# Attention weights of a graph network loaded on ScalarE's DMA queue, with their preparation in another chain

## What was changed

The attention layers' four weight loads (W0, a0, W3, a3; each a in one strided transfer of two columns) are issued by ScalarE on its own DMA queue. SyncE issues x0, x1, edges0, x2, edges1, ..., edges7 and then the other weights. ScalarE runs one Exp ahead of the wait for the weights, and scales a (four columns, `a_four`) before the product in place of scaling the product afterwards; so each matrix needs one matmul of four columns and one copy. The two matrices have their own PSUM bank and semaphores. The column with 1 - SLOPE is now squared with that factor in it, and `NORM_LIMIT` goes from 8 to 5. In later rounds SyncE's loads and stores come from the same pipeline function as the other engines' work, in nearly the same order. `WIDE` equals `SLOTS`, so buffers and the order of the units stay. `z_put` and `z_taken` are split into semaphores by kind of layer.

```diff
-NORM_LIMIT = 8.0
+NORM_LIMIT = 5.0
+WIDE = 8
+SP_LAG = 8
 # SyncE
+            def load_first(k):
+                sp.dma_start(edges[:, k]..., adj_v[k]).then_inc(edges_loaded[k], 16)
+
             for k in range(SLOTS):
                 sp.dma_start(xin[:, k]..., x_v[k]).then_inc(x_loaded[k], 16)
-                if k == 0:
-                    for i, (w, a) in enumerate(((w0, a0), (w3, a3))):
-                        sp.dma_start(w_gat[i][:, 0:D], w).then_inc(gat_loaded, 16)
-                        sp.dma_start(a_gat[i][:, 0:1], a[0:D, :]).then_inc(gat_loaded, 16)
-                        sp.dma_start(a_gat[i][:, 1:2], a[D:2 * D, :]).then_inc(gat_loaded, 16)
-                sp.dma_start(edges[:, k]..., adj_v[k]).then_inc(edges_loaded[k], 16)
-                if k == 3:
-                    for r, m in enumerate((m0, m1, m2, m3)):
-                        sp.dma_start(a_rel[:, r:r + 1], m...).then_inc(loaded, 16)
+                if 1 <= k <= SLOTS:
+                    load_first(k - 1)
+            load_first(SLOTS - 1)
+            for r, m in enumerate((m0, m1, m2, m3)):
+                sp.dma_start(a_rel[:, r:r + 1], m...).then_inc(loaded, 16)
             sp.dma_start(w_rel[:, :, :], ...).then_inc(loaded, 16)
             sp.dma_start(bias[:, :], ...).then_inc(loaded, 16)
...
+            pipeline([(load_x, SP_LAG, FIRST), (load_edges, SP_LAG, FIRST), (store, SP_LAG + 1, LAST)])
 # ScalarE
+            for i, (w, a) in enumerate(((w0, a0), (w3, a3))):
+                act.dma_start(w_gat[i][:, 0:D], w).then_inc(gat_loaded[i], 16)
+                act.dma_start(a_gat[i][:, :], a.rearrange("(c p) o -> p (c o)", c=2),
+                              allow_slow_non_contiguous=True).then_inc(gat_loaded[i], 16)
             act.wait_ge(ident_ready, 7)
-            act.wait_ge(wT_done, 2)
-            for i in range(2):
-                last = act.activation(w_gatT[i][:, :], ps_w[:, i * D:(i + 1) * D], ACT.Copy)
-            last.then_inc(wT_ready, 1)
-            act.wait_ge(wa_done, 2)
-            act.activation(norms[:, :], ps_w[:, 256:260], ACT.Square).then_inc(norms_ready, 1)
+            act.activation(junk[:, 0:1], ones[:, :], ACT.Exp)
             for i in range(2):
-                act.activation(w_gat[i][:, D:D + 1], ps_w[:, 257 + 2 * i:258 + 2 * i], ACT.Copy)
-                act.activation(w_gat[i][:, D + 1:D + 2], ps_w[:, 256 + 2 * i:257 + 2 * i], ACT.Copy, scale=1 - SLOPE)
-                act.activation(w_gat[i][:, D + 2:D + 3], ps_w[:, 257 + 2 * i:258 + 2 * i], ACT.Copy, scale=SLOPE - 1)
-                last = act.activation(w_gat[i][:, D + 3:D + 4], ps_w[:, 257 + 2 * i:258 + 2 * i], ACT.Copy, scale=SLOPE)
-            last.then_inc(constants, 1)
+                act.wait_ge(gat_loaded[i], GAT_WEIGHTS)
+                act.activation(a_four[i][:, 0:1], a_gat[i][:, 1:2], ACT.Copy)
+                act.activation(a_four[i][:, 1:2], a_gat[i][:, 0:1], ACT.Copy, scale=1 - SLOPE)
+                act.activation(a_four[i][:, 2:3], a_gat[i][:, 1:2], ACT.Copy, scale=SLOPE - 1)
+                act.activation(a_four[i][:, 3:4], a_gat[i][:, 1:2], ACT.Copy, scale=SLOPE).then_inc(a_scaled, 1)
+                act.wait_ge(wT_done, i + 1)
+                act.activation(w_gatT[i][:, :], ps_w[i][:, 0:D], ACT.Copy).then_inc(wT_ready, 1)
+            for i in range(2):
+                act.wait_ge(wa_done, i + 1)
+                act.activation(w_gat[i][:, D:D + 4], ps_w[i][:, 256:260], ACT.Copy).then_inc(constants, 1)
+            for i in range(2):
+                last = act.activation(norms[:, 2 * i:2 * i + 2], ps_w[i][:, 256:258], ACT.Square)
+            last.then_inc(norms_ready, 1)
 # TensorE
-            pe.wait_ge(gat_loaded, GAT_WEIGHTS)
             for i in range(2):
-                pe.transpose(ps_w[:, i * D:(i + 1) * D], w_gat[i][:, 0:D], ident[:, :]).then_inc(wT_done, 1)
-            pe.wait_ge(wT_ready, 1)
+                pe.wait_ge(gat_loaded[i], GAT_WEIGHTS)
+                pe.transpose(ps_w[i][:, 0:D], w_gat[i][:, 0:D], ident[:, :]).then_inc(wT_done, 1)
             for i in range(2):
-                pe.matmul(ps_w[:, 256 + 2 * i:258 + 2 * i], w_gatT[i][:, :], a_gat[i][:, :],
-                          start=True, stop=True).then_inc(wa_done, 1)
-            pe.wait_ge(constants, 1)
+                pe.wait_ge(wT_ready, i + 1)
+                pe.wait_ge(a_scaled, i + 1)
+                pe.matmul(ps_w[i][:, 256:260], w_gatT[i][:, :], a_four[i][:, :], start=True,
+                          stop=True).then_inc(wa_done, 1)
+            pe.wait_ge(constants, 2)
```

More of the change, by code:

```diff
@@ L29 @@
 NOT_LAST, FIRST, LAST = (0, 1, 2), (0,), (3,)
-ORDER = [(layer, rnd * SLOTS + k) for rnd in range(ROUNDS) for layer in range(4) for k in range(SLOTS)]
+ORDER = [(layer, first + k) for first in range(0, B, WIDE) for layer in range(4) for k in range(WIDE)]
 UNIT = {unit: n for n, unit in enumerate(ORDER)}
@@ L62, in pipeline @@
 def pipeline(stages):
-    for s in range(len(ORDER) + LAG_MAX):
+    for s in range(len(ORDER) + max(LAG_MAX, SP_LAG + 1)):
         for stage, lag, layers in stages:
@@ L106, in gat_stack @@
         a_gat = [sb("a_gat0", [P, 2]), sb("a_gat3", [P, 2])]
+        a_four = [sb("a_four0", [P, 4]), sb("a_four3", [P, 4])]
         a_rel = sb("a_rel", [P, R])
@@ L115, in gat_stack @@
         xin = sb("xin", [P, SLOTS, T, D])
-        x1 = sb("x1", [P, SLOTS, T, D])
+        x1 = sb("x1", [P, WIDE, T, D])
         edges = sb("edges", [P, SLOTS, T, N], i32)
-        absent = sb("absent", [P, SLOTS, T, N], bf16)
+        absent = sb("absent", [P, WIDE, T, N], bf16)
         h = sb("h", [P, SLOTS, T, 1 + D])
@@ L133, in gat_stack @@
         val = sb("val", [P, SLOTS, T, D + 3])
-        edgesT = sb("edgesT", [P, SLOTS, T, N])
+        edgesT = sb("edgesT", [P, WIDE, T, N])
         upper = sb("upper", [P, 4, T, N])
@@ L190, in gat_stack @@
         ps_o = bank[4][:, 0:T * D].rearrange("p (t d) -> p t d", t=T)
-        ps_w = bank[6][:, :]
+        ps_w = [bank[6], bank[7]]
         ps_rel = bank[5][:, 0:N].bitcast(bf16).rearrange("p (t n) -> p t n", t=T)
@@ L237, in gat_stack @@
         v_ready = sem("v_ready")
-        z_put = sem("z_put")
+        scores_put = sem("scores_put")
+        gathered = sem("gathered")
+        rows_put = sem("rows_put")
         r_ready = sem("r_ready")
-        z_taken = sem("z_taken")
+        scores_taken = sem("scores_taken")
+        rows_taken = sem("rows_taken")
         mh_ready = sem("mh_ready")
@@ L255, in gat_stack @@
         flag_ready = sem("flag_ready")
-        gat_loaded = sem("gat_loaded")
+        gat_loaded = [sem("gat0_loaded"), sem("gat3_loaded")]
+        a_scaled = sem("a_scaled")
         loaded = sem("loaded")
@@ L273, in gat_stack @@
         G = len(STEPS)
-        GAT_WEIGHTS = 6 * 16
+        GAT_WEIGHTS = 2 * 16
         WEIGHTS = (R + 2) * 16
@@ L280, in _ @@
         def _(sp):
+            def load_first(k):
+                sp.dma_start(edges[:, k].rearrange("p t n -> p (t n)"), adj_v[k]).then_inc(edges_loaded[k], 16)
             for k in range(SLOTS):
                 sp.dma_start(xin[:, k].rearrange("p t d -> p (t d)"), x_v[k]).then_inc(x_loaded[k], 16)
-                if k == 0:
-                    for i, (w, a) in enumerate(((w0, a0), (w3, a3))):
-                        sp.dma_start(w_gat[i][:, 0:D], w).then_inc(gat_loaded, 16)
-                        sp.dma_start(a_gat[i][:, 0:1], a[0:D, :]).then_inc(gat_loaded, 16)
-                        sp.dma_start(a_gat[i][:, 1:2], a[D:2 * D, :]).then_inc(gat_loaded, 16)
@@ L289, in _ @@
-                sp.dma_start(edges[:, k].rearrange("p t n -> p (t n)"), adj_v[k]).then_inc(edges_loaded[k], 16)
-                if k == 3:
-                    for r, m in enumerate((m0, m1, m2, m3)):
-                        sp.dma_start(a_rel[:, r:r + 1], m.rearrange("(p o) -> p o", o=1)).then_inc(loaded, 16)
+                if 1 <= k <= SLOTS:
+                    load_first(k - 1)
+            load_first(SLOTS - 1)
+            for r, m in enumerate((m0, m1, m2, m3)):
+                sp.dma_start(a_rel[:, r:r + 1], m.rearrange("(p o) -> p o", o=1)).then_inc(loaded, 16)
@@ L293, in _, with load_x @@
             sp.dma_start(w_rel[:, :, :], w2.rearrange("r i o -> i r o")).then_inc(loaded, 16)
             sp.dma_start(bias[:, :], b2.rearrange("(o d) -> o d", o=1).to_broadcast([P, D])).then_inc(loaded, 16)
-            def load(g):
+            def load_x(n, layer, g):
                 k = g % SLOTS
[L299 to L302, removed]
@@ L304, in store @@
-            def store(g):
-                k = g % SLOTS
-                sp.wait_ge(result_ready, nth(LAST, UNIT[3, g]))
-                sp.dma_start(out_v[g], result[:, k].rearrange("p t d -> p (t d)")).then_inc(stored[k], 16)
[L310 to L315, removed]
+                if g + SLOTS < B:
+                    sp.wait_ge(o_taken, nth(NOT_LAST, n))
```

(108 more changed lines are left out.)

## What the kernel has to compute

```python
h = relu(layernorm(x))
# layer 0: Wh = h @ W; s1 = Wh @ a[:128]; s2 = Wh @ a[128:]
#          e = leaky_relu(s1[:, None] + s2[None, :], 0.2); e = where(adj > 0, e, -9e15)
#          out = softmax(e) @ Wh
x = x + L0(h, adj, W0, a0)
h = relu(layernorm(x))
# layer 1: e_r = leaky_relu((h * a_r) @ h.T), picked by adj == r; out = softmax(e) @ h
x = x + L1(h, adj, m0, m1, m2, m3)
h = relu(layernorm(x))
# layer 2: sum over r of (adj == r) @ h @ weight[r], + bias
x = x + L2(h, adj, weight, bias)
h = relu(layernorm(x))
# layer 3: as layer 0 with W3, a3, then elu
x = x + L3(h, adj, W3, a3)
```

## Where the time went without the edit

| | |
|---|---|
| time, median of 3 | 312.04 us (311.93 to 312.7) |
| profiled execution, own time | 311.94 us |
| its span in the profile | 310.1 us |
| TensorE busy | 287.2 us (93%) |
| VectorE busy | 270.9 us (87%) |
| ScalarE busy | 262.0 us (84%) |
| GpSimd busy | 230.8 us (74%) |
| mean DMA rate | 57 GB/s |
| edges load, issue to landing | 3.6 us (median) |
| x load, issue to landing | 2.6 us (median) |

### One profiled run, no edit

One profiled execution on the slowest core, in us unless ns is written; L12 is line 12 of the kernel. 1 busy time (PEld: TensorE's weight loads), 2 busy tenths in 40 slices (PEclk: granted clock), 3 DMA queues, 4 the chain that ended last, 5 costly groups with the idle time before them and its releaser, 6 DMA issues.

```text
span 310.1 us, 8197 instructions
## 1 busy us (share of the span) xinstructions
PE 287.2 (93%) x2314; PEld 263.1 (85%) x2314; DVE 270.9 (87%) x1355; ACT 262.0 (84%) x877; POOL 230.8 (74%) x363
## 2 busy tenths in 40 slices
PE   0699999999999999899999999899999999989991
PEld 0589887899979988799988988799997998879991
DVE  1679999979999999987999999987899999987776
ACT  1697898878999799887999789887899879987893
POOL 3877686699985778689986787679988587678910
PEclk9999999999999999999999999999999999999997
DMA  4925330000011850000011471000011100000003
GB/s 108 276 86 181 126 103 2 0 1 3 19 52 52 266 162 0 2 2 2 3 52 54 140 254 51 0 3 0 2 38 51 54 3 0 1 3 0 2 28 115
DMA packets 15983, 17.80 MB, mean 57 GB/s; under 512 B 2752, under 2 KB 11840, under 8 KB 15936
## 3 DMA queue, kind: packets, MB, share of 16 engines
q1 hardware_dynamic: 15936, 17.25, 18.1%
HBM read 13.05 MB, written 4.19 MB: 56 GB/s over the span
## 4 chain that ended last, share of the span: by engine, by line
PE 70%; ACT 22%; DVE 3%; issue 3%; SPq 1%; DMA 1%; ACTq 0%; DVEq 0%
PE bank L917 20%; PE bank L866 9%; PE bank L870 8%; PE bank L845 7%; PE bank L818 5%; PE bank L889 5%; PE bank L903 5%; ACT relu_y L513 4%; ACT expy L512 4%; ACT val L475 4%; ACT hT L444 3%; PE bank L914 3%; PE bank L877 2%; PE bank L872 2%; ACT edgesT L463 2%
## 5 line engine op out<-in xcount | busy, mean ns | idle before, releaser
L352 POOL TENSOR_TENSOR rs<-ve,minus_half 128x2 f32<-128x2 f32 x128 | 90.6, 709 | 54.7 <-DVE ve L584 53.8
L917 PE MATMUL bank<-val,pT 128*128 128x129 f32 x512 | 74.7, 275 | 0.0
L640 DVE SCALAR_TENSOR_TENSOR pT<-bank,val,edgesT 128x256 f32<-128x256 f32 x128 | 55.7, 477 | 14.2 <-PE bank L877 13.5
L917 PEld LDWEIGHTS bank<-val,pT 128*128 128x128 f32 x512 | 68.0, 193 | 0.0
L364 POOL TENSOR_TENSOR h<-h,rs 128x256 f32<-128x256 f32 x96 | 61.4, 640 | 5.0
L570 DVE BATCH_NORM_STATS2 st<-x 128x6 f32<-128x128 f32 x192 | 46.1, 281 | 0.5
L475 ACT ACTIVATE val<-bank,val 128x128 f32<-128x128 f32 x128 | 44.7, 444 | 0.0
L845 PE MATMUL bank<-w_gat,hT 128*128 128x131 f32 x256 | 41.7, 286 | 2.4 <-ACT hT L444 1.2
L358 POOL TENSOR_TENSOR h<-x,mv 128x256 f32<-128x256 f32 x64 | 39.5, 617 | 4.8
L845 PEld LDWEIGHTS bank<-w_gat,hT 128*128 128x128 f32 x256 | 34.3, 194 | 6.6 <-issue 4.2
L818 PE MATMUL bank<-ident,h 128*128 128x128 f32 x192 | 38.3, 282 | 0.2 <-DVE h L589 0.2
(11 more groups left out here) (78 smaller groups left out, 717.1 us busy)
## 6 DMA issues: line engine op xcount, KB each, us to landing
edges<-in_adj SPq DMA_DIRECT2D x32, 256.0 KB, 3.6
xin<-in_x SPq DMA_DIRECT2D x32, 128.0 KB, 2.6
out_x<-result SPq DMA_DIRECT2D x32, 128.0 KB, 1.7
w_rel<-in_L_gnn_weight SPq DMA_DIRECT2D x1, 256.0 KB, 4.6
w_gat<-in_L_gnn_W SPq DMA_DIRECT2D x2, 64.0 KB, 2.0
a_gat<-in_L_gnn_a SPq DMA_DIRECT2D x4, 0.5 KB, 2.1
a_rel<-in_L_gnn_a SPq DMA_DIRECT2D x4, 0.5 KB, 3.2
bias<-in_L_gnn_bias SPq DMA_DIRECT2D x1, 64.0 KB, 4.6
```

What stands on the lines that cost most here:

```text
L352: pool.tensor_tensor(rs[:, k], ve[:, k], minus_half[:, :], ALU.pow).then_inc(rs_ready, 1)
L640: last = dve.scalar_tensor_tensor(pT[:, n % 4, u], bank_z(n)[:, 0], val[:, k, u, D + 2:D + 3], edgesT[:, k, u], ALU.max, ALU.mult)
L917: last = pe.matmul(bank_o(n)[:, t], pT[:, n % 4, u, t * P:(t + 1) * P], values[:, u], start=(u == 0 and layer == 1), stop=(u == T - 1), sk ...
```

## A guess before measuring

The prediction took a serial chain at the start, then TensorE or VectorE at full work, to bound the kernel: 312.0 - 2.6 (earlier first mask) + 0.1 (TensorE's early matmuls) = 309.5 us, range 308.3 to 311.0.

## Measured

New time over old: 0.9957, so close to no change.

The changed kernel takes 311.5 us (median of 22 executions, 310.45 to 313.22), the kernel before 312.67 us (22 executions, 311.92 to 314.75). The ratio is 0.9957 with a 95% interval of 0.9939 to 0.9976: faster by 0.43%, about 1.3 us (the medians differ by 1.2). The forecast was 309.5 us, in a range of 308.3 to 311.0; the measured time lies above that range.

The account below looks back on a forecast made before the run.

Parts of the forecast that it names:

- The start is a serial chain and an earlier start reaches the end whole.: Loads, transposes, copies and matmuls before the first mask run serially; starting 2.6 us earlier should shorten the kernel by that.
- The table load falls into the wait.: ScalarE's function-table load at the start moves into the wait for the weights, taking 1.28 us off the path.
- The last a lands at 4.7 to 5.2 us.: Last attention weight on ScalarE's queue: issues of 0.47 us from 0.75 us, 2.05 us landing; there at 4.7, perhaps 5.2.
- From there two us to the first mask.: Transpose 0.5, copy 0.4, matmul 0.6, copy and squares 0.5 us put ScalarE's first mask at about 7.2, not 9.81.
- The first edges land by 5.3 us and do not bind, nor does the second x.: First edges, issued about 1.7 us, land by 5.3 after 3.6 us; second x, before GpSimd's root, comes earlier; neither binds.
- TensorE's slow rows give back 0.1 us.: TensorE's early matmuls, four in 1.24 us against 0.45 later, may not shift wholly with the start; 0.1 us lost.
- The strongest way to the other side: NORM_LIMIT 5 exceeded in the fourth layer sends all 32 graphs through the general path, about 1,750 us; slower given 0.05.

## Afterwards

### Why the prediction was wrong: the landing of the last a

**The main cause.** The forecast was a gain of 2.5 us; the change brought 1.2 to 1.3. The start waits for the last of the attention weights, a small load of the vector a (one half of it before, both halves in one transfer now), and this load no longer landed in 2.05 us. It was issued 1.36 us earlier than before (2.19 in place of 3.55 us) but took 4.99 us to land, at 7.18 in place of 5.6 us. The last weights gate the preparation that ScalarE has to finish before its first unit. With SyncE's first edges and all behind them held back until the weights were there, the same transfer, on the same queue and issued at the same time, landed in 2.27 us, against 4.99, 4.74, 4.73 and 5.08 us in the four profiles with the new loads and without the hold; the product of the first unit with W0 then started at 10.26 us in place of 11.19. (The median time was 310.75 us in place of 311.5, with intervals that overlap.) So the traffic that SyncE now issues beside it makes it late, and not its form or its queue. That x2 (the third graph's x), on SyncE's own queue, was issued at 2.13 and ended VectorE's wait only at 7.03 us fits: both queues had the same delay. The Trainium skill, "DMA: Bandwidth & Descriptors", section "Issuing engines are not separate DMA queues", says that DMAs of the different engines run on the same 16 DMA engines and interleave, whichever engine started them. By that rule a second queue saves the issuing time alone, and the traces agree: 1.36 us of issue was gained and 2.9 us of landing lost. How the wait divides among the DMA engines, and which of the x and edges loads beside it counts most, was not taken apart.

**Where the gain came from.** Not from the queue. With the new preparation chain and the old loads the kernel took 311.45 us, the same as with the whole change (311.5); with the old chain and the new loads it took 314.46, slower than the 312.67 before. From the landing of the last a to the first mask it was 4.2 us before and is 1.7 us now. Half of these 2.5 us is the table load, 1.28 us, which lies in the wait for the weights now. For the rest there are two candidates, the semaphores for each matrix alone and the one copy of four columns in place of four; they were not run apart.

**The steps of the prediction, one by one.**

- *The start is a serial chain and an earlier start reaches the end whole.* Right for what lies behind the second layer's start: from VectorE's check of the weights there to the end of the span it is 274.9 to 275.1 us in all eight profiles. Ahead of the check it holds only on average. From TensorE's first product with W0 to the check it took 22.8 to 25.2 us, since TensorE's slow rows last differently long (last section). The medians follow the first product roughly: 1.01 us earlier, 1.2 us less time; with the edges held back 1.94 earlier, 1.9 less; with the old chain on the new loads 1.68 later, 1.8 more; with the new chain on the old loads 1.40 earlier, 1.2 less; with transposes added on TensorE while it waited for the weights 1.27 earlier, 2.0 less.
- *The table load falls into the wait.* Right: it runs from 2.68 to 3.96 us, where it stood between the transposes and the copies before.
- *The last a lands at 4.7 to 5.2 us.* The step that failed: it landed at 7.18 us. Its 2.05 us were read from a stretch in which only one x and other weights were in flight; in the changed kernel it took 4.99 us, and 4.74 in a second profile. The issue rows gave the warning: with the change SyncE issues x1, edges0 and x2 by 2.5 us, 512 KB that used to follow the weights. The sum had a slip as well: four issues from 0.75 us at 0.47 us each put the start of the last one at 2.2 us, and 2.05 us counts from that start, so by its own numbers the a would have landed at 4.2 us and not at 4.7. With the edges held back it landed at 4.46.
- *From there two us to the first mask.* Right: 1.7 us.
- *The first edges land by 5.3 us and do not bind, nor does the second x.* In the changed kernel neither bound: ScalarE went from the preparation to the first two masks without a wait. But the 3.6 us for the edges was a median over the whole execution, and the first edges, issued at 1.67 us, took 5.0 us and were there at about 6.6. Whether they would have bound with an a in time is open, because no run had early weights and early edges together. With the edges held back the first mask started at 7.22 us, the number forecast for the change, but by another wait: the new chain was through at about 6.3 us, the first edges landed at 7.2, and the second graph's edges, which ScalarE masks before it copies the first hT, at 9.16, so that the first product with W0 came 1.94 us earlier than before and not 2.6. With the old loads and the new chain the second x, issued at 4.50 us behind all the weights, held the first h through GpSimd's root. Both are waits of those orders of loading. They show that early weights paid for with late edges or a late x bring less than 2.6 us.
- *TensorE's slow rows give back 0.1 us.* The sign can't be told. Of the 1.01 us that the first product came earlier, 0.54 was left at VectorE's check in the first pair of profiles; in the second pair 1.30 us at the product had become 1.44 at the check. That fits the two first profiles, which differ by 0.5 us only, while the medians differ by 1.2.
- *The strongest way to the other side* was the lowered norm limit, with the general path for all graphs at about 1,750 us. It did not happen: the kernel took 311.5.

The miss is 2.0 us (311.5 against 309.5). The first mask came 1.7 us later than forecast (8.87 in place of 7.2 us), by the late a. Another part is the point it started from: the forecast subtracted from 312.04, the median of three executions, while that of 22 is 312.67. These 0.6 us are chance. The two together are 0.3 us more than the miss, which is within the spread of the executions.

### What to carry to other kernels

A landing time holds for the traffic in which it was measured. If a change moves a small load beside large ones, take its landing from a stretch with that traffic, and ask first which transfer the whole start waits for. Here a second issuing queue did not shield that transfer (4.99 us to land); keeping the bulk behind it did (2.27 us). When a bound at the start is moved, list the next arrivals that the in-order engines take before the first useful hand-over: with the weights in front, the second graph's edges or the second graph's x set the first product, so what is put behind the weights has its price too.

### What the runs showed of the hardware

TensorE's rows at the start run at half speed for a time that differs between executions of one and the same kernel. Four passes of a 128x131 f32 product take 1.24 us at first and 0.61 later; the chain of waits counts 0.45. The granted clock column (the third number from the end) reads 1.00 in the windows from 8 to 20 us all the same, so here the level has to be read from the rows: their ratio is that of 1.2 to 2.4 GHz. From the changed kernel's first profile, a window and two rows of TensorE's timeline:

```profile
14.00:16.00 2.00, 1.91 (x11) 1.91 (x12) 1.58 (x7) 1.49 (x7) 0.98 (x2) 1.00 0.06 16
```

```profile
14.09 1.24 PE L855 MATMUL bank<-w_gat,hT 128*128 128x131 f32 x4
...
19.46 0.61 PE L855 MATMUL bank<-w_gat,hT 128*128 128x131 f32 x4
```

The rows halved near 15.9 us in one execution of the kernel before and near 22.0 in another, near 16.1 and 20.4 in two of the changed kernel, with TensorE at work on its units since 10.6 and 9.6 us. The later change went with 2.4 us more time in the first pair (311.94 and 314.34) and, although the second execution started its first product 0.25 us earlier, with 1.25 us more in the second (311.49 and 312.74). The 22 executions of either kernel spread over 2.8 us. Differences of this size can make up most of that, but only two executions of each have a trace, and what sets the moment was not found. The Trainium skill, "TensorE: Matmul & The Clock Gate", Part 1 on the HAM clock gate, section "What's actually happening", says that the number of matmuls at the lower clock level at a kernel's start varies between runs of the same kernel; the repeated profiles agree. A change at the start of a kernel is therefore not to be judged by one profile: the start of the first dependent row says more than the span.
